# Last block of a four-block transformer kernel: loads moved into the norm, the shared-key attention as one flat run, averages read with step zero

### Which function is being tuned?

```python
def bitnet_linear(x, W, b):
    i_scale = jnp.maximum(jnp.max(jnp.abs(x)), 1e-08) / 127.0
    qx = jnp.clip(jnp.round(x / i_scale), -128.0, 127.0)
    ...
    return out + b
vis = bitnet_linear(dinov2_features, W_d2v, b_d2v)
image_embeds = bitnet_linear(vis, W_img, b_img)
fused = bitnet_linear(text_embeddings, W_txt, b_txt)
for Wa, ba in ((W_att0, b_att0), (W_att1, b_att1)):
    kv = bitnet_linear(image_embeds, Wa, ba)
    k = jnp.concatenate([kv, kv], axis=-1)
    scores = jnp.einsum('bse,bpe->bsp', fused, k) * inv_sqrt_e
    attn = jax.nn.softmax(scores, axis=-1)
    fused = fused + 0.1 * jnp.einsum('bsp,bpe->bse', attn, k)
avg_img = jnp.mean(image_embeds, axis=1, keepdims=True)
concatenated = jnp.concatenate([fused, jnp.broadcast_to(avg_img, (b, s, e))], axis=-1)
h = jax.nn.relu(bitnet_linear(concatenated, W_f1, b_f1))
return bitnet_linear(h, W_f2, b_f2)
```

### What was edited?

- `layernorm` takes a further list, `constants`, for GpSimd. `load` now also issues `kv` and the six weight loads, and its end waits for `kv` too. The constants, and the averages' scaling by 1/S (now on GpSimd), run in the norm's block. The two blocks that held them (2 and 5 above) are gone.
- The attention is written as 16 steps without a loop. The last outputs of the first layer overlap with the first steps of the second. For the second layer VectorE takes, after each sequence's last `add`, the maximum of its 2 x 256 columns (`largest`), into `fused_max`; the maximum over the averages comes first.
- `global_quant` (`l3q3`) gets these maxima and doesn't scan.
- The block that copies the averages (8) is gone; the products with the averages read one column with step zero, 256 times for each of two sequences.

```diff
-def layernorm(K, name, load=None, keep=None, have_stats=False, maxima=None):
+def layernorm(K, name, load=None, keep=None, have_stats=False, maxima=None, constants=None):
...
+            if constants:
+                @block.gpsimd
+                def _(pool):
+                    constants(pool)
...
-def shared_key_attention(K, name, F, kv, area):
+def shared_key_attention(K, name, F, kv, area, avg, maxima):
...
-                with pe.Fori(0, A) as i:
-                    for b in range(B):
-                        scores(i, b)
-                        if b >= 2:
-                            turn(i, b - 2)
-                        if b >= 3:
-                            outputs(i, b - 3)
-                    turn(i, B - 2)
-                    outputs(i, B - 3)
-                    turn(i, B - 1)
-                    outputs(i, B - 2)
-                    outputs(i, B - 1)
+                for n in range(N + 3):
+                    if n < N:
+                        scores(n)
+                    if 2 <= n < N + 2:
+                        turn(n - 2)
+                    if n >= 3:
+                        outputs(n - 3)
...
+                def largest(n):
+                    b = n % B
+                    dve.wait_ge(added, n + 1)
+                    dve.tensor_reduce(maxima[:, KD * b:KD * (b + 1)], F[:, :, b * S:(b + 1) * S], AX, ALU.max, apply_absolute_value=True)
+                dve.tensor_reduce(maxima[:, KD * B:KD * B + 1], avg[:].rearrange("p k b -> p (k b)"), AX, ALU.max, apply_absolute_value=True)
+                sum_halves(0)
+                for n in range(N + 3):
+                    if n + 1 < N:
+                        sum_halves(n + 1)
+                    if n < N:
+                        maximum(n)
+                    if 1 <= n < N + 1:
+                        factors(n - 1)
+                    if 2 <= n < N + 2:
+                        copy_turned(n - 2)
+                    if n >= 3:
+                        add(n - 3)
+                    if n >= N - B + 4:
+                        largest(n - 4)
+                largest(N - 1)
...
+            sp.dma_start(kv, K.kv).then_inc(kv_in, 16)
+            for e in range(E - 2):
+                sp.dma_start(wu[:, e * KD:(e + 1) * KD, :], a["L3_ffn_W1"][e].rearrange("(k p) n -> p k n", p=P)).then_inc(K.w_loaded, 16)
             sp.wait_ge(loaded, 16 * (len(ws) + 4))
...
+            sp.wait_ge(kv_in, 16)
...
-        with nc.Block() as block:
-            @block.vector
-            def _(dve):
-                dve.tensor_scalar(avg[:], avg[:], 1.0 / S, None, ALU.mult)
-
-            @block.sync
-            def _(sp):
-                sp.wait_ge(kv_in, 16)
...
-        with nc.Block() as block:
-            @block.vector
-            def _(dve):
-                for k in range(KD):
-                    dve.tensor_copy(qa[:, 2 + k, :].rearrange("p (b s) -> p b s", s=S), avg_q[:, k, :].unsqueeze(2).to_broadcast([P, B, S]))
...
-                        last = pe.matmul(bank[u % 4][:], q["f1"][:, k, m * P:(m + 1) * P], qa[:, k, c * CH:(c + 1) * CH], start=k == 0, stop=k == 3)
+                        x = qa[:, k, c * CH:(c + 1) * CH].rearrange("p (b s) -> p b s", s=S) if k < KD else avg_q[:, k - KD, 2 * c:2 * c + 2].unsqueeze(2).to_broadcast([P, 2, S])
+                        last = pe.matmul(bank[u % 4][:].rearrange("p (b s) -> p b s", s=S), q["f1"][:, k, m * P:(m + 1) * P], x, start=k == 0, stop=k == 3)
```

More of the change, by code:

```diff
@@ L1999, in shared_key_attention @@
     R, L = 4, 3
+    N = A * B
     sc, tp, yb, kb_t = bank[0:3], bank[3:5], bank[5:7], bank[7]
@@ L2103, in _ @@
+                for n in range(N + 1):
+                    if n < N:
+                        exponentials(n)
+                    if n:
+                        normalise(n - 1)
+                    if n < N:
+                        copy_keys(n)
             @block.vector
@@ L2140, in _, with sum_halves @@
[L2140 to L2158 removed]
+                def sum_halves(n):
+                    b = n % B
+                    if n >= 2:
+                        dve.wait_ge(s_done, n - 1)
+                    if n >= B:
+                        dve.wait_ge(added, n - B + 1)
+                    dve.tensor_tensor(fs[:, n % 2, :], F[:, 0, b * S:(b + 1) * S], F[:, 1, b * S:(b + 1) * S], ALU.add).then_inc(fs_ok, 1)
@@ L2674, in l3_both, with constants @@
         consts = K.sem("l3x_consts")
-        with nc.Block() as block:
-            @block.sync
-            def _(sp):
-                sp.dma_start(kv, K.kv).then_inc(kv_in, 16)
-                for e in range(E - 2):
-                    sp.dma_start(wu[:, e * KD:(e + 1) * KD, :], a["L3_ffn_W1"][e].rearrange("(k p) n -> p k n", p=P)).then_inc(K.w_loaded, 16)
-            @block.gpsimd
-            def _(pool):
-                pool.memset(ones[:], 1.0).then_inc(consts, 1)
-                pool.wait_ge(consts, 1)
-                pool.affine_select(out=before[:], in_=ones[:], compare_op=ALU.is_gt, fill=0.0, base=0, pattern=[[1, P]], channel_multiplier=-1)
-                pool.memset(lift[:], Q_LIFT)
-                for e in range(E):
-                    pool.memset(base[:, e:e + 1], float(e * EXPERT_ROWS))
-                pool.iota(token[:], pattern=[[P, NT]], base=0, channel_multiplier=1)
-                pool.iota(index_i[:], pattern=[[1, SLOT_TILES]], base=0, channel_multiplier=0).then_inc(consts, 1)
-                pool.wait_ge(consts, 2)
-                pool.tensor_copy(index[:], index_i[:])
+        def constants(pool):
+            pool.memset(ones[:], 1.0).then_inc(consts, 1)
+            pool.wait_ge(consts, 1)
+            pool.affine_select(out=before[:], in_=ones[:], compare_op=ALU.is_gt, fill=0.0, base=0, pattern=[[1, P]], channel_multiplier=-1)
+            pool.memset(lift[:], Q_LIFT)
+            for e in range(E):
+                pool.memset(base[:, e:e + 1], float(e * EXPERT_ROWS))
+            pool.iota(token[:], pattern=[[P, NT]], base=0, channel_multiplier=1)
+            pool.iota(index_i[:], pattern=[[1, SLOT_TILES]], base=0, channel_multiplier=0).then_inc(consts, 1)
+            pool.wait_ge(consts, 2)
+            pool.tensor_copy(index[:], index_i[:])
+            avg_max = K.avg[:].rearrange("p k b -> p (k b)")
+            pool.tensor_scalar(avg_max, avg_max, 1.0 / S, None, ALU.mult)
+        text_max = sb("text_max", [P, KD * NC])
+        layernorm(K, "l3x_ln", load, have_stats=K.first < 6, maxima=text_max, constants=constants)
+        hid_max, avg_q = sb("hid_max", [P, NC * KN]), sb("avgq", [P, KD, B], BF16)
+        colsum, inv, out_scale = sb("colsum", [P, D]), sb("inv", [P, 1]), sb("oscale", [P, 2])
         FUSED, avg = XT, K.avg
```

157 lines of the change are left out of this document (60 added, 97 removed).

### Where does the old version spend its time?

The page is one execution under the profiler, slowest core; times in us unless marked ns, Lnnn a source line. Parts: engine busy times, 40 slices in busy tenths (PEclk is TensorE's granted clock), DMA queues, the critical chain, the costliest instruction groups (busy, mean ns, idle before and its releaser), DMA issues. The chain is left out here.

```text
span 1710.8 us, 28597 instructions
## 1 busy us (share of the span) xinstructions
PE 1438.1 (84%) x9199; PEld 1135.1 (66%) x9223; DVE 993.9 (58%) x2394; ACT 797.3 (47%) x1925; POOL 602.8 (35%) x806
## 2 busy tenths in 40 slices
PE   4689999599999999677799997784757549999995
PEld 3468888577777777444677664462534439989895
DVE  3778888855555555578666664734765434343432
ACT  2553444465555555378555652413647323333331
POOL 0156782363343333220554442900102522222222
PEclk9799999899999999989899999886988669999998
DMA  8000005049200000100000003006003821111110
GB/s 274 19 13 19 26 25 161 4 134 283 65 1 1 1 2 2 38 1 4 13 2 1 2 25 123 14 23 250 1 0 99 267 79 51 52 46 52 46 54 7
DMA packets 67340, 97.46 MB, mean 57 GB/s; under 512 B 7792, under 2 KB 56832, under 8 KB 66176
## 3 DMA queue, kind: packets, MB, share of 16 engines
q1 hardware_dynamic: 61920, 82.94, 15.8%
q0 software_dynamic: 5280, 12.74, 2.2%
HBM read 61.86 MB, written 35.63 MB: 57 GB/s over the span
## 5 line engine op out<-in xcount | busy, mean ns | idle before, releaser
L1330 POOL TENSOR_SCALAR XT<-XT,l1x_rs 128x256 f32<-128x256 f32 x256 | 117.7, 478 | 191.9 <-DVE l1x_rs L1214 191.9
L2531 PE MATMUL bank<-l3x_wd,CT 128*128 x624 | 144.8, 386 | 8.2 <-issue 7.5
L1218 DVE TENSOR_REDUCE l1x_nmax<-bank 128x2 f32<-128x512 f32 x128 | 87.4, 684 | 110.2 <-PE bank L1040 110.2
L1157 ACT ACTIVATE XT<-bank,l1x_nmax 128x256 f32<-128x256 f32 x256 | 118.8, 471 | 68.6 <-DVE l1x_nmax L1218 68.5
L2519 PEld LDWEIGHTS bank<-XT,l3x_qw 128*128 128x128 f32 x1248 | 147.9, 194 | 3.5 <-issue 0.9
L2519 PE MATMUL bank<-XT,l3x_qw 128*128 128x128 f32 x1248 | 148.4, 277 | 1.0 <-issue 0.5
L2531 PEld LDWEIGHTS bank<-l3x_wd,CT 128*128 128x128 f32 x624 | 116.5, 192 | 27.7 <-issue 12.9
L1052 PE MATMUL bank<-ident,XT 128*128 128x128 f32 x768 | 120.7, 280 | 7.5 <-DVE l2x_pt L1225 3.5
L766 DVE SCALAR_TENSOR_TENSOR X<-bank,l0f_gates,X 128x256 f32<-128x256 f32 x288 | 118.9, 473 | 1.1 <-PE bank L673 1.1
L1052 PEld LDWEIGHTS bank<-ident,XT 128*128 128x128 f32 x768 | 84.6, 140 | 41.3 <-issue 20.7
L1225 DVE COPY l1x_pt<-bank 128x512 f32<-128x512 f32 x128 | 87.8, 686 | 30.8 <-PE bank L1052 30.8
(11 more groups left out here) (529 smaller groups left out, 3892.4 us busy)
## 6 DMA issues: line engine op xcount, KB each, us to landing
slots<-blank SPq DMA_DIRECT2D x9, 1987.5 KB, 22.5
l3x_wu<-in_L_ffn_W SPq DMA_DIRECT2D x8, 1024.0 KB
l3x_wd<-in_L_ffn_W SPq DMA_DIRECT2D x8, 1024.0 KB
XT<-slots SPq DMA_DIRECT2D x39, 132.5 KB, 2.1
l0f_wu<-in_L_ffn_upT SPq DMA_DIRECT2D x18, 128.0 KB, 2.2
l0f_wd<-in_L_ffn_downT SPq DMA_DIRECT2D x18, 128.0 KB, 2.3
X<-in_x SPq DMA_DIRECT2D x1, 2048.0 KB, 8.3
l0x_later<-in_L_xattn_W_f1T SPq DMA_DIRECT2D x1, 2048.0 KB
```

Source lines behind the costliest of these rows:

```text
L1157: act.activation(pr[n % 3][:, i, q, :], sc[(2 * n + i) % 3][:, q * S:(q + 1) * S], ACT.Exp, bias=nmax[:, n % 3, i, q:q + 1], accum_out=sum ...
L1218: dve.tensor_reduce(nmax[:, n % 3, i, :], sc[(2 * n + i) % 3][:].rearrange("p (q s) -> p q s", q=QT), AX, ALU.max, negate=True).then_inc(m ...
L1330: pool.tensor_scalar(t, t, rs[:, n % 3, i, q:q + 1], 1.0, ALU.mult, ALU.mult).then_inc(norm_ok, 1)
L2531: last = pe.matmul(y_b[i % 2][:, 0:D], hT[i % 2][:, m, :], wd[:, ds(e * HT + m, 1), :].rearrange("p a n -> p (a n)"), start=m == 0, stop=m ...
```

### What were the times without the change?

| | us |
|---|---|
| median of 3 runs (1694.05 to 1701.17) | 1698.03 |
| the profiled execution | 1712.53 |
| its span, first to last instruction | 1710.8 |
| TensorE busy (products) | 1438.1 (84%) |
| VectorE busy | 993.9 (58%) |
| ScalarE busy | 797.3 (47%) |
| GpSimd busy | 602.8 (35%) |

### What did the forecast say?

In the touched part, the engine that comes last to each all-engine barrier was taken to bound the kernel. Gains of 3.4 + 1.4 + 4.3 + 4.7 + 2.7 = 16.5 us off 1698.03 gave 1681.5, range 1670 to 1692.

### What happened to the run time?

The edit saved 1.1% of the run time.

| | before | after |
|---|---|---|
| median of the timed runs, us | 1699.12 (1694.05 to 1701.17, 4 runs) | 1681.38 (1680.26 to 1683.29, 4 runs) |
| the profiled execution | 1712.53 | 1680.26 |
| its span | 1710.8 | 1678.4 |
| block's first load to the feed-forward layer's last maximum | 148.4 | 128.5 |

The ratio is 0.9892, with a 95% interval of 0.9869 to 0.9914. The forecast, 1681.5 with a range of 1670 to 1692, holds the time. But the median fell by 17.7 us, and the steps that the change touches (the last row: the touched part) became 19.9 us shorter in the profile where the sum said 16.5. One step was thus sized too small; the medians, whose difference is 14.6 to 22.3 us by the interval, can't tell 16.5 from 19.9. That the forecast is met to 0.1 us is partly luck.

What follows compares the result with a forecast made beforehand.

Steps and rivals of the forecast that it cites:

- (a): Norm's end: key and weight loads issued in the norm's block, whose end waits for the keys; 3.4 us gained (0.5 to 4.3).
- 1164 + 7.6 - 1.2: Keys' landing at 1170.4: queue run dry from 1164, today's 7.6 us for the keys, less about 1.2 of start.
- Rival 1: Norm's end: small pieces ahead hold the queue, keys land late; -0.4 to 0.5 instead of 3.4, 1684.5 to 1685; chance 0.09.
- (b): Between linear layer and attention: the scaling's block and the loop's set-up go; 1.4 us gained (1.0 to 1.6).
- (c): Attention as one run of 16 steps: 6.4 from overlapping trips, less 2.1 for three reductions; 4.3 us gained (3.0 to 6.4).
- 9.2 - 2.8 = 6.4: Attention: 9.2 us gained between score maxima 7 and 8, less 2.8 that the second filling gave back.
- laid out by hand at 10.0: Attention's draining: last add plus last reduction end 10.0 us after the last score maximum, as the last add does now.
- (d): After the attention: VectorE's scan of XT for its maximum goes; 4.7 us gained.
- (e): Ahead of the feed-forward layer: the block copying the averages goes, step-zero reads taken as free; 2.7 us gained.
- rivals 2 and 3: First feed-forward layer: step-zero reads at half rate, 13.8 back, 1695.3, chance 0.06; or quarter rate, 41.5, 1723, chance 0.04.
- Rival 4: Stage behind, routing: waits move; a 5.8 us stall goes, 1675.7, or one more appears, 1687.3; chance 0.15, half each side.
- Rival 5: Attention: the step grows so that the flat run gains nothing, 1685.8; chance 0.06.

Runs made afterwards that it cites:

- e2: Changed kernel with SyncE's wait for the keys moved out of the norm to ahead of GpSimd's first copy in the attention: 1680.78 us, ratio to before 0.9892.
- e4: Changed kernel with the keys' wait moved to GpSimd in the attention and the six weight loads issued there: 1677.75 us; in more rounds 1676.00.
- e6: Changed kernel without the eight reductions in the attention, with the scan of XT and the averages after it: 1682.78 us.
- e12: Kernel before, with VectorE in each draining copying out a step's turned result ahead of the previous step's add: 1691.63 us, ratio 0.9967.
- e7: Changed kernel with the block that copies the averages put back and all products reading with step one: 1681.47 us.
- e1: Kernel before, unchanged, profiled a second time: 1695.37 us (one run).

### Why was the prediction right, and where it was not?

**(a) Norm's end, 3.4 predicted, 2.3 measured** at the gap. The mechanism was right, and so was the claim that the last issue ends 0.8 to 0.9 before the keys land and that waiting late alone is worth less than 1 us: e2 gave 0.7. The rule of the Trainium skill to issue early and wait late, "DMA: Bandwidth & Descriptors", Rules for kernel authors, is worth its 4.9 us here only if SyncE isn't held at the block's end by further issues: the wait alone, moved late, brought 0.7. Mis-sized was the landing, "1164 + 7.6 - 1.2": it has the keys 6.4 us behind `qw`, and they landed 7.8 behind it, 7.6 to 8.2 in the ten profiles with this order. In e4 nothing stands behind the keys, so the DMA share shows how they end:

```profile
1168.00:1169.00 1.00, 0.58 (x2) 0.50 (x2) 0.29 (x3) 0.00 (x0) 0.00 (x0) 0.50 0.77 328
1169.00:1170.00 1.00, 0.00 (x0) 0.00 (x0) 0.96 (x2) 0.88 (x1) 0.00 (x0) 0.50 0.38 164
1170.00:1171.49 1.49, 0.00 (x0) 0.00 (x0) 1.46 (x2) 1.22 (x1) 0.00 (x0) 0.50 0.13 55
```

The mean over 16 engines falls to 0.38 and 0.13 for the last 2.5 us: the wait is for the last engines' pieces, not for the bytes at 426 GB/s. Why those come late isn't settled. The small pieces ahead are little evidence: `b1` landed 9.4 to 10.0 us after its issue with the keys behind it, but 8.2, 8.3, 8.3 and 9.3 in the four profiles of the old order. The barrier's crossing took 0.5 where the text had 0.35. Rival 1 fails, since the gap shrank, by 2.3 and by 1.7 with the second profiles; its lower end leaves that crossing out.

**(b) 1.4 predicted, 1.5 measured.** GpSimd's constants cost nothing beside the norm that is clear of the spread: from the first load to VectorE's end 14.1 to 14.2 us in the old order's four profiles, 14.1 to 14.4 in the new one's ten.

**(c) Attention, 4.3 predicted, 8.8 measured.** This is the term that was mis-sized; that the trips overlap and that VectorE sets the pace was right. By its terms:

- From score maximum 7 to 11, 6.7 gained (18.23 to 11.56 us) where the text had 9.2 - 2.8 = 6.4: right.
- From 11 to 15, 0.5 lost where it had 2.1: the steps' slack took in most of three reductions (e6 prices the three at 1.0). The text named such slack as a bound and didn't take it. (Its other bound, 3.0 "if four reductions count", is the figure for five; four give 3.6.)
- From the first sum to maximum 7, counted at nothing, 1.9 gained. It goes with the granted clock of the two executions, 0.85 and 0.92, and not with the change: in the second profile of before, at 0.92, it gives 0.0. But there maxima 7 to 11 took 20.4 us at 0.83, so that profile's total is 62.8 again, by chance.
- The draining, laid out by hand at 10.0, took 9.3 with five more reductions in it, 0.7 gained. The layout missed the order: in the flat run the copy stands ahead of the add, which e12 prices at 2.5 us per draining and e6 confirms (7.6 without reductions), and the five reductions then cost 1.8, where the text had next to nothing. Two errors, 2.5 and 1.8, nearly hid each other.

The signs it gave were near: score maxima 2.88 apart from step 3 to 12 (2.95 said), 3.26 for the last three (3.6 said).

**(d) 4.7 and (e) 2.7** came as predicted, 4.7 and 2.7 to 3.0, and rivals 2 and 3 (step zero slower) fail by e7. The rule of the Trainium skill, "SBUF — State Buffer", the note on cachelines under Door 1, agrees with the trace, 0.863 us per unit with step zero in half of the products.

**The sum.** 16.5 predicted, 19.9 in one pair of profiles, 18.2 with the second profile of after, and 14 to 18 in the medians. The places give 2.3 + 1.5 + 8.8 + 4.7 + 3.0 = 20.3, less 0.4 by which the norm itself was longer in that pair. A gain in (a) taken 1.1 too high, one in (c) 4.5 too low, and medians that scatter by several microseconds happened to meet at 1681.4. Rival 4 took the stall of the earlier trace rows for the kernel's. It was gone in the profile after, but e1 shows it gone from the old code too, so taking the sum from the median and not counting that stall was the right choice. Rival 5 fails.

### What carries over to other kernels?

Transfers that a block issues behind others can hold its end twice, by the wait and by the issuing itself; here moving one of them later gave 0.7 us or nothing, and moving both 4.9. In a software pipeline read the draining for the order of independent steps on the busiest engine: what feeds another engine goes ahead of what only finishes, which was worth 2.5 us per draining here. And before a stall in a profile is counted as a thing to gain, profile the same kernel a second time.

### What did the runs show of the hardware?

Six issues of 1 MB took SyncE 12.2 us behind 2 MB of ternary weights and 2 MB of keys, 6.4 behind the keys alone, and 3.3 with nothing ahead. A scaling of 128x2 on VectorE that started while a GpSimd instruction ran never ended before it, 151 times of 151; it took up to 0.69 us in place of 0.17.

TensorE's granted clock in a draining isn't the same from one execution to the next, 1.00 and a mean of 0.86 of full speed for the same code. The last four products of that draining (L2057) took 1.13 us at the full level, 2.4 GHz, and 2.07 at the half level, 1.2 GHz. The first draining in the first and in the second profile of before, score maximum 7 to the trip's last add:

```profile
1213.05:1223.26 10.21, 5.88 (x30) 4.16 (x30) 5.98 (x14) 4.16 (x10) 0.40 (x1) 1.00 0.01 2
```

```profile
1204.54:1215.61 11.07, 6.88 (x30) 4.71 (x30) 6.04 (x13) 4.25 (x11) 0.42 (x1) 0.86 0.01 1
```

TensorE is busy for 5.88 of 10.21 and 6.88 of 11.07 us there. The flat run has no such gap in its work, and in all ten profiles with it the clock is 1.00 from maximum 7 to the attention's end. That the gap is what lets the clock fall isn't shown: in e12 and in the first profile of before it stayed at 1.00 through the gap. The first profile of the changed kernel:

```profile
1203.66:1215.22 11.56, 10.42 (x57) 8.20 (x57) 10.93 (x30) 8.33 (x28) 1.60 (x4) 1.00 0.00 1
```
